# Mamba-style scan with a routed MoE: the two experts of a slot alternate over the partitions, and one transfer to 128 partitions brings their gates

**Trace summary.** The page is one execution under the profiler, slowest core; times in us unless marked ns, Lnnn a source line. Parts: engine busy times, 40 slices in busy tenths (PEclk is TensorE's granted clock), DMA queues, the critical chain, the costliest instruction groups (busy, mean ns, idle before and its releaser), DMA issues. The chain is left out here.

```text
span 600.7 us, 8042 instructions
## 1 busy us (share of the span) xinstructions
PE 518.7 (86%) x1666; PEld 279.2 (46%) x1666; DVE 498.6 (83%) x1158; ACT 469.5 (78%) x922; POOL 468.8 (78%) x430
## 2 busy tenths in 40 slices
PE   2169889989899889998898988999899988998895
PEld 1036345545455444564454535555355544553442
DVE  3658898879988799887988799889999889886774
ACT  2758898778887798796986988888988887885662
POOL 2499798777989689786989879897899769765554
PEclk9999999997999999998999999999999999999999
DMA  9969998999999998999999999899999999899991
GB/s 203 301 176 254 257 242 232 224 249 259 251 265 260 251 279 258 244 243 251 241 279 262 272 286 254 251 268 288 272 283 244 251 263 262 237 236 243 256 250 48
DMA packets 67634, 149.34 MB, mean 249 GB/s; under 512 B 16032, under 2 KB 33024, under 8 KB 67584
## 3 DMA queue, kind: packets, MB, share of 16 engines
q1 hardware_dynamic: 65712, 147.07, 96.6%
q10 hardware_dynamic: 1872, 1.75, 1.1%
HBM read 143.03 MB, written 5.77 MB: 248 GB/s over the span
## 5 line engine op out<-in xcount | busy, mean ns | idle before, releaser
L1083 PE MATMUL DN<-act,down 128*128 128x512 f32 x512 | 264.4, 599 | 1.4 <-ACT act L710 1.3
L532 POOL TENSOR_TENSOR bc_rows<-dtx_all,bc_rows 128x512 f32<-128x512 f32 x128 | 164.1, 1283 | 87.0 <-DMA bc_rows<-bc_dram 86.8
L710 ACT ACTIVATE act<-relu 128x512 f32<-128x512 f32 x272 | 169.3, 623 | 69.7 <-DVE relu L880 63.9
L880 DVE SCALAR_TENSOR_TENSOR relu<-U,gate_rows 128x512 f32<-128x512 f32 x256 | 173.5, 678 | 42.7 <-DMA gate_rows<-gate_dram 19.2
L1033 PE MATMUL U<-x_hi,up_hi 128*128 128x512 f32 x256 | 159.0, 621 | 42.5 <-DVE relu L880 41.0
L541 POOL TENSOR_TENSOR yacc<-yacc,bc_rows 128x512 f32<-128x512 f32 x120 | 154.1, 1284 | 7.4 <-DVE bc_rows L892 7.1
L939 DVE TENSOR_TENSOR_SCAN DC<-DC,carry,bc_rows 128x512 f32<-128x512 f32 x96 | 122.7, 1278 | 0.0
L1033 PEld LDWEIGHTS U<-x_hi,up_hi 128*128 128x128 f32 x256 | 48.5, 189 | 144.7 <-DVE relu L880 105.6
L1083 PEld LDWEIGHTS DN<-act,down 128*128 128x128 f32 x512 | 96.3, 190 | 28.4 <-ACT act L710 5.6
L1035 PE MATMUL U<-x_hi,up_lo 128*128 128x512 f32 x256 | 102.0, 399 | 0.0
L1034 PE MATMUL U<-x_lo,up_hi 128*128 128x512 f32 x256 | 101.9, 398 | 0.0
(11 more groups left out here) (113 smaller groups left out, 503.8 us busy)
## 6 DMA issues: line engine op xcount, KB each, us to landing
bc_rows<-bc_dram SPq DMA_DIRECT2D x128, 512.0 KB, 10.7
gate_rows<-gate_dram SPq DMA_DIRECT2D x256, 256.0 KB, 8.7
xs<-in_L_attn_x SPq DMA_DIRECT2D x8, 256.0 KB, 5.7
down<-in_L_ffn_down_w SPq DMA_DIRECT2D x4, 512.0 KB, 7.3
xr<-in_L_attn_x SPq DMA_DIRECT2D x8, 256.0 KB, 11.5
rest_kept_dram<-rest SPq DMA_DIRECT2D x8, 256.0 KB, 9.1
out<-res SPq DMA_DIRECT2D x8, 256.0 KB, 7.7
dtx_all<-in_L_ffn_up_w SPq DMA_DIRECT2D x3, 512.0 KB, 6.6
```

Of the source, the lines that this page charges most:

```text
L532: g.tensor_tensor(b, dtx_all[:, sl(c)], b, ALU.mult).then_inc(dbp_done, 1)
L710: a.activation(act_at(c, slot), relu[:, slot % 2, :], ACT.Square).then_inc(sq_done, 1)
L880: v.scalar_tensor_tensor(out=relu[:, slot % 2, :], in0=U[slot % 2][:, :], scalar=0.0, in1=gate_rows[:, k // 2 % SBUFS, slot % 2, :], op0=A ...
L1083: mm(DN[:, :], w, act_at(c, slot), start=slot == 0, stop=slot == SLOTS - 1).then_inc(down_done, 1)
```

**Starting point.**

| what | value |
|---|---|
| median of 3 runs | 610.81 us |
| lowest, highest | 602.62, 615.13 us |
| profiled execution, its span | 602.45 us, 600.7 us |
| PE busy | 518.7 us (86%) |
| DVE busy | 498.6 us (83%) |
| ACT, POOL busy | 469.5, 468.8 us (78%) |
| DMA share of 16 engines in packets | 96.6% (SP's queue) |
| moved by DMA | 149.34 MB, mean 249 GB/s |

**Task.**

```
dt = soft_clamp(softplus(xn @ Wdt.T + bdt)); B = xn @ WB.T; C = xn @ WC.T      # 16 states
h  = exp(dt*A) * h + dt*B*xn                 # one step per token, per feature and state
h  = h * min(20 / |h|, 1);  y = sum_n h*C + Dp*xn

tidx, tw = route(xn)                         # 64 experts in 8 groups, 4 groups, then 8 experts
routed = sum_e c[:, e] * (relu(xn @ up[e])**2 @ down[e])      # up: 128x64, down: 64x128
shared = relu(xn @ sup)**2 @ sdown                            # width 256
```

**Change tried.** The partitions of a slot now hold unit 0 of expert 2s, unit 0 of expert 2s+1, unit 1 of expert 2s, and so on. Three things follow in the code. The gates of both experts for two slots come with one DMA, whose source reads [64 times][2 experts][1024 values] and whose target is all 128 partitions; DVE waits for 16 and not 32. The split of the up weights into high and low parts reads the raw weights with a step of 64 values between neighbours, and writes them in the new order (ACT's copy, and DVE's and POOL's subtraction). The down weights of a quarter come with two DMAs of 64 partitions, every second one, in place of one of 128.

```diff
+        def side_by_side(t):
+            return t.rearrange("p (j e i) -> p j i e", e=2, i=I)
+
+        def paired(t):
+            return t.rearrange("p (j i e) -> p j i e", e=2, i=I)
...
-                sp.dma_start(down[:, e0 // 2:e1 // 2, :],
-                             down_in[e0:e1].rearrange("(j e) i h -> (e i) j h", e=2)).then_inc(w_down[q], 16)
+                for e in range(2):
+                    sp.dma_start(down[e:P:2, e0 // 2:e1 // 2, :],
+                                 down_in[e0:e1].rearrange("(j e) i h -> e i j h", e=2)[e]).then_inc(w_down[q], 16)
...
-                for half in range(2):
-                    for r in range(GCOPIES):
-                        part = slice(half * I + r * I // GCOPIES, half * I + (r + 1) * I // GCOPIES)
-                        row = half * PAIRS + 2 * i
-                        sp.dma_start(gate_rows[part, j, :, :],
-                                     gate_rows_of(c)[r:r + 1, row:row + 2].broadcast_to([I // GCOPIES, 2, CT])
-                                     ).then_inc(g_loaded[j], 16)
+                both = gate_rows_of(c)[0].rearrange("(e s) t -> e s t", e=2)[:, 2 * i:2 * i + 2, :]
+                sp.dma_start(gate_rows[:, j, :, :], both.unsqueeze(0).broadcast_to([I, 2, 2, CT])
+                             ).then_inc(g_loaded[j], 16)
...
-                g.tensor_tensor(up_lo[:, cols], up_raw[q], up_hi[:, cols].bitcast(F32),
+                g.tensor_tensor(paired(up_lo[:, cols]), side_by_side(up_raw[q]), paired(up_hi[:, cols].bitcast(F32)),
                                 ALU.subtract).then_inc(up_split, 1)
...
-                a.activation(up_hi[:, cols], up_raw[q], ACT.Copy).then_inc(up_high, 1)
+                a.activation(paired(up_hi[:, cols]), side_by_side(up_raw[q]), ACT.Copy).then_inc(up_high, 1)
...
-                    dve.wait_ge(g_loaded[k // 2 % SBUFS], 32 * (k // 2 // SBUFS + 1))
+                    dve.wait_ge(g_loaded[k // 2 % SBUFS], 16 * (k // 2 // SBUFS + 1))
...
-                            pe.wait_ge(w_down[(pair - 3) // (PAIRS // QUARTERS)], 16)
+                            pe.wait_ge(w_down[(pair - 3) // (PAIRS // QUARTERS)], 32)
```

More of the change, by code:

```diff
@@ L783, in constants @@
                     split = slice(0, E * I // QUARTERS)
-                    v.tensor_tensor(up_lo[:, split], up_raw[0], up_hi[:, split].bitcast(F32),
+                    v.tensor_tensor(paired(up_lo[:, split]), side_by_side(up_raw[0]), paired(up_hi[:, split].bitcast(F32)),
                                     ALU.subtract).then_inc(up_split, 1)
```

**Outcome.** Change in run time: -4.8%.

| | before | changed |
|---|---|---|
| median | 610.26 us (602.62 to 615.13, 4 runs) | 572.65 us (571.96 to 574.56, 4 runs) |
| ratio of the two | | 0.9518 (95%: 0.9465 to 0.957) |
| span of the profiled execution | 600.7 us | 572.8 us |

The change made the kernel 4.8% faster. The ratio and its interval compare undisturbed executions alone; by the medians of all runs the step is 6.2%. The forecast was 567 us with a range of 552 to 592, so the time lies in the range, 5.7 us above the forecast.

The account below looks back on a forecast made before the run. DMA was taken as the bound, slowed by gate transfers to 64 neighbouring partitions (235 against 414 GB/s). Savings of 12.0 + 21.6 + 2.3 - 1.0 = 34.9 us from 602.45 gave 567 us, range 552 to 592.

Parts of the forecast that it names:

- What bounds it: Whole kernel: DMA, with gates at 235 and bc_rows at 414 GB/s; 509 us of service before the change.
- The gates at bc_rows' rate: Gate transfers to 128 partitions move at 414 GB/s, needing 162 us in place of 286; DMA stops setting the pace.
- A: The forecast itself, chance 0.60: 554 to 577 us, gate burst at about 400 GB/s.
- C: Rival, chance 0.12: gate engines always meet in pairs, 235 GB/s as now, time stays at 599 to 615 us.
- B: Rival, chance not stated alone: gate engines meet for a while, burst between 235 and 400 GB/s, 577 to 598 us.
- D: Rival, chance 0.06: new source makes gate transfers slower; three engines meeting would give 138 GB/s and 709 us.
- the waits that should nearly vanish: DVE's and POOL's waits for DMA, 19.2 us before L880 and 86.8 us before the product with B's row.
- chunk 7: Last chunk, DMA-bound before: PE unhindered needs 57.1 us in place of 69.5; 12.0 us saved.
- chunks 1 to 6: Middle chunks: 66.0 us each in place of 69.6, 21.6 us saved (bounds 19.2 and 30.6).
- chunk 0: First chunk, POOL busy for 64.31 of 69.3 us: 67.0 us taken, 2.3 saved (bounds 0 and 4).
- start: Splitting the up weights with a step costs 1.0 us (bound 5); later down weights cost nothing (bound 2).
- The stepped reading: Split of up weights: 17% longer, ACT 0.7 us and POOL 1.2 us in all; upper bound twice the time.

Follow-up runs that it names:

- run 5: Kernel before, each gate transfer bringing one row in place of two (half the gate bytes), still two transfers to 64 partitions: 568.76 us, ratio to before 0.9336.
- run 6: Changed kernel with half of the gate bytes, the first row used for both slots of a pair: 571.36 us.
- Run 9: Changed kernel itself, run again as a control: 572.46 us (571.18 to 576.03), ratio to before 0.9461.
- run 7: Changed kernel with the start as before: up weights split without the step, down weights in four transfers, experts' units mixed: 572.45 us.
- run 12: Changed kernel with the old gate transfers, two to 64 neighbouring partitions, each from one expert's rows: 610.67 us (596.09 to 614.05).
- run 8: Changed kernel with the three subtractions of up weights moved from POOL to DVE, before chunk 0: 570.09 us.
- run 4: Kernel before, old partition order, gates in one transfer to 128 partitions with source's outermost count 2: 1548.29 us, one run.
- run 10: Changed kernel with the three subtractions on DVE, the second quarter's at slot 19 instead of 24: 569.89 us, ratio to before 0.9403.
- run 2: Changed kernel, each gate transfer split by slot into two of 256 KB to all 128 partitions: 572.39 us, ratio to before 0.9471.
- run 1: Changed kernel, gates in two transfers to partitions 0 to 63 and 64 to 127, alternating source: 631.32 us, ratio to before 1.0446.

**Why the prediction was right.**

*What bounds it.* The step from a DMA share of 96.6% to two kinds with different rates, 414 and 235 GB/s, was right, and run 5 confirms its use: with 366 us of service in place of 509, both estimates from these rates, the old kernel takes 568.76 us.

*The gates at bc_rows' rate.* Right in what it does to the time, and not quite in the rate. The sign that I had named was the stretch from 39 to 46 us: about 400 GB/s for A, 235 for C, between them B. It has 348, so it lies between, nearer to A; the 416 of its last two microseconds are partly bc_rows'. The 266 GB/s at a share of 1.10 between 41 and 42 us could be engines that meet for a while and then go on, as B says; no run tells. The time is A's, not B's (577 to 598), since by then DMA was no longer what set the pace: halving the gate bytes brings 1.3 us more (run 6). C and D didn't happen. Of the waits that should nearly vanish, DVE's did (2.0 us), while POOL's kept 20.2 of 86.8; halved bytes leave 13.7 of them.

*The terms.* In the spans 27.9 us were saved (600.7-572.8), against 34.9 in the sum. By part:

| part | forecast | measured |
|---|---|---|
| chunk 7 | 12.0 | 76.3-64.2 = 12.1 |
| chunks 1 to 6 | 21.6 | 417.6-400.5 = 17.1 |
| chunk 0 | 2.3 | 69.3-70.4 = -1.1 |
| start | -1.0 | 33.8-33.9 = -0.1 |
| tail behind chunk 7 | 0 | 3.7-3.8 = -0.1 |

The 1.0 us put at the start was for the split of the weights, of which POOL's share falls into chunk 0.

Chunk 7 is within 0.1 us: PE's 57.1 us for 34 slots, built from the distance of its matmuls where nothing held it, came out as 57.6.

Chunks 1 to 6 were mis-sized; by how much differs between executions. I took 66.0 us each and called 66.4, the fastest seen, an upper bound; here it was 66.75. But the profiled execution is the slowest of its four (574.56 us). Run 9's, of the same kernel, took 571.18 us, and its chunks 1 to 6:

```profile
104.20:501.40 397.20, 377.61 (x1250) 206.45 (x1249) 366.69 (x859) 346.24 (x692) 348.73 (x320) 1.00 0.81 272
```

That is 66.2 each, 20.4 us saved of the 21.6, at the same DMA share, and no more than the 66.1 and 66.2 that runs 5 and 6 need over chunks 1 to 5 with fewer bytes. So 66.0 was good, and the further 0.5 us per chunk in the first trace can't be laid to the transfers. One fast chunk is one draw, no bound.

That PE or DVE would be without idle time in these chunks was not borne out. PE is busy for 94% of them and DVE for 92%, and the chain of work that ended last is mostly elsewhere:

```profile
POOL 28%; issue 22%; DVE 18%; PE 14%; ACT 8%; DMA 8%; SPq 1%; POOLq 1%; DVEq 0%; ACTq 0%
```

PE's 14% of the whole span are 80 us, and chunk 7 holds 57.6 of them. What bounds chunks 1 to 6 is not shown.

Chunk 0 was the step that failed, in every trace. I had read POOL's 64.31 of 69.3 us and yet took 67.0 for it without DMA's waits. Its length, from PE's first U of chunk 0 to the first of chunk 1:

| kernel | gates | subtractions | from, to | us |
|---|---|---|---|---|
| before | old transfers | plain, on POOL | 33.12, 102.73 | 69.6 |
| run 5 | half the bytes | plain, on POOL | 32.91, 102.54 | 69.6 |
| run 7 | new transfers | plain, on POOL | 32.87, 102.53 | 69.7 |
| changed | new transfers | stepped, on POOL | 33.42, 103.91 | 70.5 |
| run 12 | old transfers | stepped, on POOL | 33.54, 103.95 | 70.4 |
| run 8 | new transfers | stepped, on DVE | 34.90, 100.99 | 66.1 |

How the gates come makes no difference, so DMA didn't bound this chunk before either, and there was nothing to save. The stepped subtractions add 0.8 us, nearly the 0.9 by which POOL's work in it grew (64.31 to 65.18; the eight transfers of down weights came and went with them, so the two aren't told apart), and taking 7.9 us of work from POOL shortens it by 4.4. It is POOL's.

The stepped reading was sized in between. These are the groups that answer to the earlier trace rows:

```profile
L509 POOL TENSOR_TENSOR up_lo<-dtx_all,up_hi 128x1024 fp32r<-128x1024 f32 x2 | 5.3, 2652 | 0.0
...
L724 ACT ACTIVATE up_hi<-dtx_all 128x1024 fp32r<-128x1024 f32 x3 | 3.8, 1272 | 0.0
```

ACT's copy went from 1042 to 1272 ns (22% more), POOL's subtraction from 2364 to 2652 ns (12%), each near the 17% that I took, and far from twice. DVE's one subtraction went from 1211 to 1239 ns (2%). ACT's lay beside other work. What the Trainium skill (SBUF — State Buffer, note on SBUF cachelines) states, that accesses that leave a 16-byte line pay a penalty, holds in its direction, with these sizes; the upper half of my bound was not reached.

*The runs' spread.* That it should shrink with the DMA bound was right: the four runs before lay 12.5 us apart, the four after 2.6 us. So the median came out 1.9 us below the profiled execution, where it was 8 us above before. The trace before was of an execution as fast as the fastest run, the one after of the slowest of its four, so the parts above add up to 27.9 us where the medians lie 37.6 us apart; the forecast of 34.9 us lies between. The wide range hid two terms that were too large, chunk 0's by 3.4 us and that of chunks 1 to 6 by 1.2 to 4.5.

**What to carry to other kernels.**

A DMA share near 1 is a question, not an answer. Look for a stretch in which one kind of transfer runs alone, and compare GB/s between kinds; where the slower ones go to neighbouring partitions of one half, spread their targets, by one transfer or by two with a step of 2. Look at the outermost count of the source: one that began with a count of 2 used 2 of 16 engines here (run 4), one that began with 64 did not have this loss. And once a shared bound goes, look chunk by chunk at which engine is next: here POOL in the first, which DMA had not bounded at all, and PE in the last; between them no single engine is shown.

**What the runs showed of the hardware that was not expected.**

- Where DVE's subtraction of two operands in SBUF was under way, POOL's operations that began beside it took longer: POOL's wsum from 0.19 to 1.05 us and wroot from 1.04 to 1.81 in run 8, masked to 1.91 us in run 10 from 0.86 in the kernel before. Moving work from POOL to DVE gave 2.6 us where the length of chunk 0 alone promised 4.4.
- Transfers with 2 KB per partition instead of 4 KB ran at 291 GB/s in the burst (run 2), against 348 in the changed kernel, and the kernel was not slower (572.39 us).

```profile
39.00:46.00 7.00, 3.18 (x10) 1.31 (x8) 4.71 (x7) 3.36 (x7) 6.82 (x7) 1.00 0.94 291
```

- Two halves whose sources alternate between two rows took 631 us, where the same two halves with a plain source took 596 to 614. The burst rates were 236 and 242 GB/s, so the burst alone doesn't show the loss; it is likely where the kinds mix. In run 1, chunk 6 alone took 82 us, with 194 to 203 GB/s in its first 54 us at a DMA share of 1.02 to 1.05. Why isn't settled.
